# One-core Mamba-2 plus mixture-of-experts block: table of expert slots by one-hot products, a reordered head, stores and gathers

## What was changed

The 32 indirect scatters, the table in DRAM and its read-back go. Instead VectorE writes, for each of the 32 columns of (token, expert) pairs, a one-hot matrix of the place in the tile (`place`) and one of the tile, multiplied by token tile, partition, one and three bf16 pieces of the weight (`who`); 32 matmuls accumulate their products into the table by slot, and a few VectorE operations turn that into row numbers and weights. The work on expert weights is moved from the last-but-one scan tile to the last. The head runs the router and the time steps first and then the convolved pairs; the gate pairs of group 0 run inside scan tile 0, the fold of `norm_w` into the output weights too, and all low parts of the input weights are made by VectorE. In each scan tile the sum of squares, the variance and the output row are taken later, and the queue of stores has another order. In the expert tiles the adds of a tile are issued one tile later, behind one more gather.

The diff, cut (indentation taken off):

```diff
--- before.py
+++ after.py
-ON_POOL = (3, 5, 7, 8)
+FIRST = (0, 1, 2, 4, 5, 3, 6, 7, 8)
...
-    store_xn(1)
     sp.dma_start(wo[:, :, :], w_out).then_inc(wo_in, 16)
     sp.dma_start(row[:, :], row_in.broadcast_to([P, ROW_N])).then_inc(row_in_s, 16)
...
     store_rows(0)
     load_decays(0)
     load_decays2(0)
     load_res(0)
+    store_xn(1)
...
     for t in range(T):
         g, c = t // 2, t % 2
+        if t == 0:
+            load_decays(1)
         if c == 0 and g + 2 < G:
             load_x(g + 2)
-        if t + 1 < T:
+        if 0 < t < T - 1:
             load_decays(t + 1)
         if t:
             load_decays2(t)
-            store(t - 1)
-            load_res(t)
         if c == 0 and g + 2 < G:
             store_xn(g + 2)
         if c == 0 and g + 1 < G:
             store_rows(g + 1)
+        if t:
+            store(t - 1)
+            load_res(t)
         if t == T - 3:
             sp.wait_ge(in_full, NP * (G - 1))
-            sp.dma_start(lag[:, :], lag_in).then_inc(lag_in_s, 16)
+            sp.dma_start(tabc[:, :], tab_in.broadcast_to([P, TAB_N])).then_inc(tab_in_s, 16)
...
-    def put(first, last):
-        pool.wait_ge(pairs_done, 3)
-        pool.wait_ge(tab_set, 16)
-        for n in range(first, last):
-            pool.indirect_dma_start(tab_d, bass.IndirectOffsetOnAxis(ap=slot_row[:, n:n + 1], axis=0),
-                                    pairs[:, n, :], None).then_inc(tab_put, 16)
     for t in range(T):
         g, c = t // 2, t % 2
         if t < T - 1:
...
             pool.wait_ge(dec_done, t + 1)
             need(pool, st, t)
             pool.tensor_tensor(xdd[:, :, :, :], xdt[:, :, :, :], heads(dec, c), ALU.mult).then_inc(xdd_done, 1)
-        if t == T - 2:
-            put(18, 22)
         if c == 0 and g + 2 < G:
             root(g + 2)
         if t:
             sums(t - 1)
-        if t == T - 3:
-            put(0, 6)
-        elif t == T - 2:
-            put(22, 26)
-        if t:
+        if t == T - 1:
             factor(t - 1)
-        if t == T - 3:
-            put(6, 10)
-        elif t == T - 2:
-            put(26, 32)
-            pool.wait_ge(tab_put, 16 * 2 * T)
-            pool.dma_start(tab[:, :, :], tab_d.rearrange("(p j) c -> p j c", p=P)).then_inc(tab_in_s, 16)
         if t == T - 1:
             break
         pool.wait_ge(yoff, 2 * t + 2)
         need(pool, cadd, 2 * t)
         pool.tensor_tensor(carry[:, :, :, :], carry[:, :, :, :], heads(cd, c), ALU.mult).then_inc(cdec, 1)
-        if t == T - 3:
-            put(10, 14)
+        if t:
+            factor(t - 1)
         pool.wait_ge(yd, 2 * t + 2)
         pool.wait_ge(ye, 2 * t + 2)
         pool.tensor_tensor(y[:, :, :], y[:, :, :], e2[:, :, :], ALU.add).then_inc(yadd, 1)
         pool.wait_ge(yadd, t + 1)
         pool.wait_ge(inz_free, NZ * (g + 1))
         pool.tensor_tensor(y[:, :, :], y[:, :, :], zs[g % 2][:, :, c * P:(c + 1) * P], ALU.mult).then_inc(ygate, 1)
-        if t == T - 3:
-            put(14, 18)
...
         pool.indirect_dma_start(xg[j % 2][:, :], None, xn_d,
-                                bass.IndirectOffsetOnAxis(ap=tab[:, j, 0:1].bitcast(U32), axis=0)
+                                bass.IndirectOffsetOnAxis(ap=idx[:, j:j + 1], axis=0)
                                 ).then_inc(xg_in[j % 2], 16)
     def add_rows(j):
...
-    pool.wait_ge(tab_in_s, 16)
+    pool.wait_ge(idx_done, 1)
...
     gather(2)
-    for j in range(J + 1):
+    for j in range(J + 2):
         if j + 3 < J:
             gather(j + 3)
-        if j:
-            add_rows(j - 1)
+        if j >= 2:
+            add_rows(j - 2)
...
+    act.wait_ge(dt_in, 32)
+    act.activation(a_bc[:, :], a_bc[:, :], ACT.Exp).then_inc(a_done, 1)
+    router_rows(0)
     weight_high(1)
+    scores(0)
     weight_high(2)
-    router_rows(0)
-    weight_high(3)
+    step_exp(0)
     act.wait_ge(prep, 5)
     stage(0, 0)
-    scores(0)
+    weight_high(3)
+    stage(0, 1)
     weight_high(4)
-    stage(0, 1)
-    step_exp(0)
+    stage(0, 2)
     weight_high(5)
+    stage(0, 3)
     group_high(1)
+    decay_factors(0)
+    kernel_part(0, 0, 4)
+    stage(0, 4)
+    kernel_part(0, 1, 4)
+    router_rows(1)
+    gated(0, NX - 1)
+    kernel_part(0, 2, 4)
+    scores(1)
     weight_high(6)
-    stage(0, 2)
+    step_exp(1)
     weight_high(7)
-    act.wait_ge(dt_in, 32)
-    act.activation(a_bc[:, :], a_bc[:, :], ACT.Exp).then_inc(a_done, 1)
-    stage(0, 3)
+    kernel_part(0, 3, 4)
     weight_high(8)
-    router_rows(1)
-    stage(0, 4)
-    scores(1)
-    stage(0, 5)
-    step_exp(1)
-    stage(0, 6)
-    stage(0, 7)
-    stage(0, 8)
-    decay_factors(0)
-    kernel_part(0, 0, 1)
-    act.wait_ge(wo_in, 16)
-    act.wait_ge(c_in, 64)
-    for b in range(XB):
-        act.activation(wo[:, b, :], wo[:, b, :], ACT.Copy, scale=norm_w[:, b:b + 1]).then_inc(wo_done, 1)
+    def fold(first, last):
+        act.wait_ge(wo_in, 16)
+        act.wait_ge(c_in, 64)
+        for b in range(first, last):
+            act.activation(wo[:, b, :], wo[:, b, :], ACT.Copy, scale=norm_w[:, b:b + 1]).then_inc(wo_done, 1)
     for t in range(T):
         g, c = t // 2, t % 2
...
+        if t == 0:
+            for n in range(NX, NP):
+                stage(0, n)
...
-        if t == T - 2:
-            act.wait_ge(yd, 2 * T - 4)
+        if t == T - 1:
+            act.wait_ge(tok_done, 1)
+            load_expert(act, 3)
             load_expert(act, 4)
...
+        if t == 0:
+            fold(0, XB)
...
+    def probabilities():
+        dve.wait_ge(e1, 1)
+        route.step(dve.tensor_scalar(p1[:, :], m2[:, :], 1.0, None, ALU.add))
+        route.after()
+        route.step(dve.reciprocal(i1[:, :], p1[:, :]))
+        route.after()
+        route.step(dve.tensor_scalar(pp[:, 0:T], i1[:, :], 0.5, None, ALU.mult))
+        route.after()
+        route.step(dve.tensor_tensor(pp[:, T:2 * T], pp[:, 0:T], m2[:, :], ALU.mult))
+        for n in range(3):
+            route.after()
+            route.step(dve.tensor_copy(pieces[:, n, :], pp[:, :]))
+            if n < 2:
+                route.after()
+                route.step(dve.tensor_tensor(pp[:, :], pp[:, :], pieces[:, n, :], ALU.subtract))
+    def table_row():
+        def by_tile(ap):
+            return ap.unsqueeze(2).broadcast_to([P, 2 * T, J])
+        dve.wait_ge(ctap, 3 * CB * G)
+        dve.wait_ge(tab_in_s, 16)
+        route.after()
+        one = who[:, :, 2, :]
+        route.step(dve.tensor_tensor(one, by_tile(hi_f[:, :]),
+                                     tabc[:, TAB["tile"]].unsqueeze(1).broadcast_to([P, 2 * T, J]), ALU.is_equal))
+        route.after()
+        dve.tensor_tensor(who[:, :, 0, :], one, by_tile(tabc[:, TAB["tok_tile"]]), ALU.mult).then_inc(who_done, 1)
+        dve.tensor_scalar(who[:, :, 1, :], one, part[:, 0:1], None, ALU.mult).then_inc(who_done, 1)
+        for n in range(3):
+            dve.tensor_tensor(who[:, :, 3 + n, :], one, by_tile(pieces[:, n, :]), ALU.mult).then_inc(who_done, 1)
+    def table_place(k):
+        dve.wait_ge(in_full, NP * G)
+        dve.tensor_tensor(place[:, k * T:(k + 1) * T, :],
+                          lo_f[:, k * T:(k + 1) * T].unsqueeze(2).broadcast_to([P, T, P]),
+                          tabc[:, TAB["iota"]].unsqueeze(1).broadcast_to([P, T, P]), ALU.is_equal
+                          ).then_inc(place_done, 1)
+    def table():
+        def given(n):
+            return pi[0][:, :, :].rearrange("p a l -> p (a l)")[:, n * J:(n + 1) * J]
+        rows, pads = w1[:, :, :], w2[:, :, :]
+        rows, pads = (a.rearrange("p t e -> p (t e)")[:, 0:J] for a in (rows, pads))
+        route.step(dve.tensor_scalar(pads, tabc[:, TAB["pad"]], part[:, 0:1], None, ALU.add))
+        dve.wait_ge(tok_done, 1)
+        route.step(dve.tensor_scalar(rows, given(0), float(P), None, ALU.mult))
+        route.step(dve.tensor_copy(prob[:, :], given(3)))
+        route.after()
+        route.step(dve.tensor_tensor(rows, rows, given(1), ALU.add))
+        route.step(dve.scalar_tensor_tensor(out=pads, in0=given(2), scalar=-1.0, in1=pads, op0=ALU.add, op1=ALU.mult))
+        route.step(dve.tensor_tensor(prob[:, :], prob[:, :], given(4), ALU.add))
+        route.after()
+        dve.tensor_tensor(idx[:, :], rows, pads, ALU.subtract).then_inc(idx_done, 1)
+        dve.tensor_tensor(prob[:, :], prob[:, :], given(5), ALU.add).then_inc(prob_done, 1)
...
-    weight_low(0)
-    normalise(0)
-    group_low(0)
     dve.wait_ge(wr_hi, 1)
     dve.tensor_tensor(wrs[:, :, C:2 * C], wr_raw[:, :, :], wrs[:, :, 0:C].bitcast(F32), ALU.subtract
                       ).then_inc(wr_done, 1)
+    normalise(0)
+    weight_low(0)
+    group_low(0)
     weight_low(1)
-    statistics(1)
-    spread(1)
+    time_steps(0, 0, 2)
     dve.wait_ge(c_in, 64)
     dve.tensor_scalar(conv_w[:, :, :], conv_w[:, :, :], 0.5, None, ALU.mult).then_inc(prep, 1)
     dve.tensor_scalar(conv_b[:, :], conv_b[:, :], 0.5, None, ALU.mult).then_inc(prep, 1)
```

(217 more changed lines are left out.)

101 lines of the change are left out of this document (41 added, 60 removed).

## The computation

```python
xn = layernorm(x)
# mixer
z, xBC, dt = split(xn @ in_proj_w.T)            # 1024, 1280, 16 columns
dt = softplus(dt + dt_bias)
xBC = silu(conv_b + causal_conv4(xBC, conv_w))  # -> x (1024), B (128), C (128)
y = scan(x * dt, B, C, exp(-exp(A_log) * dt)) + D_skip * x
y = y * silu(z)
y = y * rsqrt(mean(y * y) + 1e-5) * norm_w
mix = y @ out_proj_w.T
# experts
scores = xn @ w_gate_router.T                   # 8 experts
weights = softmax(top2(scores))
moe = sum over the two experts of
      weight * (silu(xn @ w_gate.T) * (xn @ w_up.T)) @ w_down.T
out = x + mix + moe
```

## Baseline

| | |
|---|---|
| median of 3 runs | 825.16 us (824.12 to 832.34) |
| profiled execution | 827.09 us, span of its trace 825.3 us |
| TensorE matmul busy | 665.3 us (81%) |
| VectorE busy | 533.0 us (65%) |
| ScalarE busy | 372.6 us (45%) |
| GpSimd busy | 359.2 us (44%) |
| DMA | 80.91 MB, mean 98 GB/s |

### One profiled run, no edit

How to read it: one execution, slowest core, us unless ns; L and a number is a source line. 1 busy time by engine, 2 the same in 40 slices (tenths; PEclk the granted TensorE clock), 3 DMA queues, 4 the chain that set the end, 5 groups by cost and what they waited for, 6 DMA issues and landing times. The chain is left out here.

```text
span 825.3 us, 12621 instructions
## 1 busy us (share of the span) xinstructions
PE 665.3 (81%) x4157; PEld 536.8 (65%) x4158; DVE 533.0 (65%) x1097; ACT 372.6 (45%) x786; POOL 359.2 (44%) x258
## 2 busy tenths in 40 slices
PE   4774899799799799879989988652767898998992
PEld 4774777677579578667767775531436787777772
DVE  5873879679788788777967986606664533333330
ACT  2637674554553644635546456061214443333331
POOL 1321335335244343433433443886344555555542
PEclk9887999999899999989999999776788999999997
DMA  8424213213123121320330220571153556565553
GB/s 268 180 73 147 97 33 103 104 51 104 53 77 123 59 78 54 112 91 27 103 128 27 77 104 1 175 214 53 42 186 84 101 103 116 102 112 113 105 94 46
DMA packets 32996, 80.91 MB, mean 98 GB/s; under 512 B 5842, under 2 KB 10962, under 8 KB 30770
## 3 DMA queue, kind: packets, MB, share of 16 engines
q1 hardware_dynamic: 21522, 52.75, 18.9%
q0 software_dynamic: 10144, 21.62, 14.1%
q10 hardware_dynamic: 1280, 5.90, 2.3%
HBM read 60.42 MB, written 19.86 MB: 97 GB/s over the span
## 5 line engine op out<-in xcount | busy, mean ns | idle before, releaser
L1335 PE MATMUL pi<-xh,whl 128*128 128x256 f32 x1152 | 171.5, 293 | 5.0 <-DVE zs L906 3.3
L1335 PEld LDWEIGHTS pi<-xh,whl 128*128 128x128 f32 x1152 | 152.8, 196 | 9.7 <-issue 9.7
L900 DVE SCALAR_TENSOR_TENSOR xs<-raw,conv_w,xs 128x256 f32<-128x256 f32 x240 | 116.0, 548 | 14.9 <-ACT xs L625 14.9
L1360 PE MATMUL po<-wo,y 128*128 128x512 f32 x256 | 116.4, 609 | 4.0 <-issue 4.0
L538 POOL DMA_INDIRECT out<-yo,tab x39 | 61.8, 1586 | 80.9 <-ACT yo L768 53.2
L1335 PE MATMUL pi<-xl,whl 128*128 128x256 f32 x576 | 94.1, 287 | 0.0
L1360 PEld LDWEIGHTS po<-wo,y 128*128 128x128 f32 x256 | 48.9, 196 | 60.0 <-issue 59.8
L1335 PEld LDWEIGHTS pi<-xl,whl 128*128 128x128 f32 x576 | 81.0, 194 | 0.0
L647 ACT ACTIVATE m<-m,cs_tok 128x128 f32<-128x128 f32 x256 | 79.4, 388 | 0.5
L628 ACT ACTIVATE zs<-pi 128x512 f32<-128x512 f32 x32 | 19.1, 598 | 114.1 <-PE pi L1335 114.1
L516 POOL TENSOR_TENSOR y<-y,e 128x1024 f32<-128x1024 f32 x15 | 35.7, 2382 | 73.5 <-DVE y L1139 73.4
(11 more groups left out here) (192 smaller groups left out, 1236.9 us busy)
## 6 DMA issues: line engine op xcount, KB each, us to landing
m<-cs_d SPq DMA_DIRECT2D x16, 1024.0 KB, 4.7
e<-cs_d SPq DMA_DIRECT2D x32, 256.0 KB
w_as_read<-in_w_in SPq DMA_DIRECT2D x9, 512.0 KB, 8.6
res<-in_x SPq DMA_DIRECT2D x16, 256.0 KB
out<-o SPq DMA_DIRECT2D x16, 256.0 KB
ew<-in_w_gu ACTq DMA_DIRECT2D x5, 768.0 KB, 4.9
xin<-in_x SPq DMA_DIRECT2D x6, 512.0 KB, 3.4
xn_d<-xin SPq DMA_DIRECT2D x6, 512.0 KB, 4.0
```

What stands on the lines that cost most here:

```text
L900: dve.scalar_tensor_tensor(out=xs[par][:, b, :], in0=raw[:, b, k:k + GT], scalar=conv_w[:, b, k:k + 1], in1=xs[par][:, b, :], op0=ALU.mult ...
L1335: mm = pe.matmul(bank[:, hf, :], whl[:, n, lo, k, hf * P:(hf + 1) * P], xx[:, k, :], start=k3 == 0, stop=k3 == 11)
L1360: mm = pe.matmul(po[:, :], y[:, b, :], wo[:, b, :], start=b == 0, stop=b == XB - 1)
```

## Measured

New time over old: 0.9057, so faster.

The changed kernel takes 749.21 us (median of 10 runs, 746.25 to 752.71) against 826.47 us (824.12 to 833.42) for the kernel before in the same runs: ratio 0.9057, 95% interval 0.9028 to 0.9086. That is 77 us less. The span of its profiled execution is 748.0 us.

The account below looks back on a forecast made before the run. TensorE was taken to set the pace where it is fed, so the change pays where it starves. From 825 us, 22 (transition), 14 (experts) and 7 (head) were subtracted to give 782 us, range 765 to 803.

Parts of the forecast that it names:

- three places: Transition from scan to experts, expert tiles and head: the places the change touches, with gains of 22, 14 and 7 us.
- the transition: Scan to experts: removing scatters and moving expert work later gains 22 us net of 42 us idle.
- the expert tiles: Every second tile: adds lagging one more tile issue gathers earlier, removing some 16 waits of about 1.10 us; 14 us.
- the head: Before scan tile 0 goes on: spreading ScalarE's work and moving gates into tile 0 fills an 11.60 us hole; net about 7 us.
- forecast costs of the new table: Transition: eight wide VectorE products cost 10 to 20 us, partly in idle time, and 32 matmuls some 5 us.
- The corrections that VectorE takes over: Head: four weight corrections of half the columns of the 2048-column table product move to VectorE, "so under 9 us".
- The slower outcome: Table products and postponed work on the path (20 us), head loses 5 us, gathers stay late: about 838 us; slower 0.03.

## Review

### Why the prediction was wrong

It forecast faster, and that was right; it gave 782 us with a range of 765 to 803, and 749.21 us lies below it.

- **The failed step: it counted three places, and the largest gain was in a fourth.** It added up the transition, the expert tiles and the head, and left the middle of the scan at its old time. There the change saves 30.7 us of its 77. The main cause, and the largest single part of the gain, is the order of one queue of stores. Before, the store of a group's normalised rows stood behind the output store of the tile before, which waits until that output row is computed late in the tile. VectorE's low part of the next inputs overwrites the stored rows, so it waited for the landing (25.7 us over five tiles), TensorE waited for it (19.2 us), and its granted clock was low behind the wait (0.50 for 4 us in scan tile 4). So the 30.7 us are 19.7 us of idle time and 11.1 us in which the same matmuls ran faster. With that order alone changed, the kernel took 796.82 us instead of 826.84, and its scan tiles 1 to 11 took 330.81 us, those of the full change 330.42.
- **How it could have been seen.** The part of the diff that moves the output store and the residual load behind two other stores has no term in the forecast. The trace had the price: even tiles of 35 us beside odd ones of 31, and TensorE's third largest sum of waits, 19.2 us in five pieces. The page's share of busy time shows little of it: TensorE was busy 7 to 9 tenths in the slices there.
- **Expert tiles: mechanism right, size low.** Forecast 14 us, measured 20.8 us from the first gate product to the end. The adds issued one tile later, alone, took 806.93 us, 19.9 us less than before. The forecast took some 16 waits of somewhat under 1.10 us for gathered rows that are queued behind an add. There were 19 such waits, of 0.83 us in the mean, and with the first one of the stretch TensorE's waits for gathered rows fell by 16.0 us (23.0 to 7.0). The rest of the 20.8 us lies outside this term: all idle time of TensorE in the stretch fell by 17.7 us, and the same 928 matmuls kept it busy 3.1 us less (171.0 to 167.9). The gather stood behind the add in GpSimd's queue: in the kernel before, the gather issued at 658.24 us started 0.30 us after the add ahead of it had ended. The Trainium skill says in "PSUM — Partial Sum Buffer", section "Engine vs sequencer instructions", that GpSimd's queue is strictly first in, first out; the trace agrees with that 0.30 us.
- **Transition: mechanism right, size high.** Forecast 22 us as the net of 42 us of idle time, measured 15.3 us for scan tiles 12 to 15. That the scatters held up VectorE and TensorE holds: the kernel before without them was 23.7 us faster from tile 13 to the first gate product. But the 42 us add idle time of two engines, 22.6 us of VectorE and 19.5 us of TensorE, and VectorE's counts only where TensorE waits for it. TensorE's own idle time in these tiles fell by 17.9 us, from 47.8 to 29.9, and its busy time rose by 2.6. The forecast costs of the new table were good: 10 to 20 us of VectorE products (15.25 measured) and 5 us of matmuls (5.1). What came back onto the path was mostly VectorE's table products: TensorE waited 8.12 us in tile 14 and 4.07 us before the second half of the table matmuls, both for VectorE.
- **Head: mechanism right, size a little low.** Forecast 7 us from filling the 11.6 us in which TensorE stood in scan tile 0, measured 10.4 us. ScalarE's fold of the norm weights, moved into tile 0 by itself, brought scan tile 1 forward by 5.9 us, of which 1.6 us were lost again in tile 1; with the old head that start varies by 1.8 us from trace to trace. The corrections that VectorE takes over, put at under 9 us, took 1.2 us each, 4.9 us for the four. What of the rest falls to the router first, the gate pairs in tile 0 and the low parts of the weights was not separated.
- **What the sum was worth.** The three terms that it had gave 43 us and measured 46.6 us. The miss of 33 us is the term that it did not have, 30.7 us, and the sum of the small errors. The slower outcome that the forecast held possible, about 838 us, was added up wrongly: 825 with 20 us for the table and 5 for the head, and nothing from the gathers, is 850. It did not come: with the store order, the later adds and the fold together the kernel took 773.37 us against 829.74, so the gains add up.

### What to carry to other kernels

In a queue that issues in order, look at what each entry waits for: here a store that waited for a row computed late in the tile delayed the store behind it, and VectorE, which was to overwrite that store's buffer, waited with it. Compare tiles that should be alike; a period of two tiles (31 and 35 us here) was a wait in the longer one, and the releaser of that wait named the transfer. When a diff only reorders issues, price it by the waits of the trace as one would a change of arithmetic.

### What the runs showed of the hardware

A stall of TensorE cost more than its length: in scan tile 4 of the kernel before, 3.77 us of waiting were followed by 4 us at a granted clock of 0.50, in which the state products took 3.75 us; without the wait they took 1.98 us at 1.00. Over scan tiles 1 to 11, with five such waits of 19.2 us in sum, the same 2220 matmuls kept TensorE busy 11.1 us longer than in the changed kernel.

Small operations of VectorE took many times their usual time beside GpSimd. In the kernel before, the comparison for the experts of the tiles, 312 elements on one partition, took 4.14 us while GpSimd ran two tensor operations, and ended 0.35 us after the second:

```profile
565.87 1.94 POOL L511 TENSOR_TENSOR carry<-carry,cd 128x1024 f32<-128x1024 f32 x1
566.31 4.14 DVE L1047 TENSOR_TENSOR ecmp<-row,end 1x312 f32<-1x312 f32 x1
567.75 2.35 POOL L516 TENSOR_TENSOR y<-y,e 128x1024 f32<-128x1024 f32 x1
```

In the kernel without scatters the same operation, started 0.16 us ahead of GpSimd's, took 0.46 us. There another one, of 18 elements, which took 0.16 us in the kernel before, was the long one; it ended within 0.05 us of GpSimd's operation beside it:

```profile
545.36 2.37 POOL L509 TENSOR_TENSOR y<-y,zs 128x1024 f32<-128x1024 f32 x1
545.45 2.31 DVE L1043 SCALAR_TENSOR_TENSOR pf<-ef 1x18 f32<-1x18 f32 x1
```

So these look held until the end of a GpSimd operation that had started before them. Not every operation of VectorE beside GpSimd is: in the kernel before, a subtraction for the low part of an expert's weights took 1.74 us at 574.10 us, with GpSimd idle, and the next of its kind 1.74 us at 576.90 us, beside GpSimd; there it was GpSimd's operation that took 4.07 us, where the same one had taken 1.28 us at 548.05 us beside an idle VectorE. No run isolates this.
